# Expert tiles with a fixed copy of the first matrix as the stationary side

### Which function is being tuned?

```python
xt = x.reshape(T, D)                      # 8192 x 128, after a layer norm
tok2exp, weights = ...                    # one expert and one gate for each token
for e in range(E):                        # E = 8
    gate = jnp.where(tok2exp == e, weights, 0.0)
    h = jax.nn.gelu(xt @ W1[e], approximate=False) @ W2[e]    # 128 -> 256 -> 128
    out = out + gate[:, None] * h
```

### What was edited?

ScalarE copies the tile's first matrix from the dynamic address to a fixed buffer with two places. TensorE takes its two halves of 128 columns as the stationary side and the turned tile as the moving side, so h comes out with its 256 features on the partitions, in two halves. Gelu then writes what the second product reads; the turn of h and VectorE's copy are gone. The second product of tile n-2 follows the first product of n-1 in step n. ScalarE loads the offset from the tile table too.

```diff
-        ph = [banks[i][:, 0:FF] for i in (2, 3)]
-        pg = [banks[i][:, 0:2 * P].rearrange("p (f n) -> p f n", f=2) for i in (4, 5)]
+        ph = [banks[i][:, 0:2 * P].rearrange("p (f n) -> p f n", f=2) for i in (2, 3)]
-        hs = s.sb("hs", [P, 2, FF])
+        w1t = s.sb("w1t", [P, 2, FF])
...
-            for n in range(NT + 4):
+            for n in range(NT + 2):
                 if n < NT:
                     pe.wait_ge(xn_ready, n + 1)
                     nc.tensor.transpose(px[n % 2], xn[:, n % 2, :], m.ident[:, :]).then_inc(xt_ready, 1)
-                i = n - 4
+                i = n - 1
+                if 0 <= i < NT:
+                    pe.wait_ge(w1_copied, i + 1)
+                    pe.wait_ge(xt_copied, i + 1)
+                    for f in range(2):
+                        last = nc.tensor.matmul(ph[i % 2][:, f, :], w1t[:, i % 2, P * f:P * f + P], xt[:, i % 2, :],
+                                                start=True, stop=True)
+                    last.then_inc(h_ready, 1)
+                i = n - 2
                 if i >= 0:
-                    pe.wait_ge(ht_copied, i + 1)
+                    pe.wait_ge(gelu_ready, i + 1)
+                    wait(pe, o_ready, i - 1)
                     for f in range(2):
                         last = nc.tensor.matmul(py[i % 2], ht[:, i % 2, f, :],
                                                 w2_flat[:, D * f:][:, bass.ds(weights[i], D)], start=(f == 0), stop=(f == 1))
                     last.then_inc(y_ready, 1)
-                i = n - 1
-                if 0 <= i < NT:
-                    pe.wait_ge(xt_copied, i + 1)
-                    nc.tensor.matmul(ph[i % 2], xt[:, i % 2, :], w1_flat[:, bass.ds(weights[i], FF)],
-                                     start=True, stop=True).then_inc(h_ready, 1)
-                i = n - 2
-                if 0 <= i < NT:
-                    pe.wait_ge(gelu_ready, i + 1)
-                    for f in range(2):
-                        last = nc.tensor.transpose(pg[i % 2][:, f, :], hs[:, i % 2, P * f:P * f + P], m.ident[:, :])
-                    last.then_inc(turned, 1)
                 if n < NT:
                     weights[n] = pe.value_load(m.tile_weights[0:1, n:n + 1], min_val=0, max_val=(E - 1) * FF)
...
+            act.wait_ge(w_loaded, 32)
+            act.wait_ge(tiles_done, 1)
+            first_matrices = w1[:, :, :].rearrange("p e n -> p (e n)")
             for n in range(NT + 1):
                 if n < NT:
+                    weight = act.value_load(m.tile_weights[0:1, n:n + 1], min_val=0, max_val=(E - 1) * FF)
+                    wait(act, h_ready, n - 1)
+                    nc.scalar.activation(w1t[:, n % 2, :], first_matrices[:, bass.ds(weight, FF)], ACT.Copy).then_inc(w1_copied, 1)
                     act.wait_ge(xt_ready, n + 1)
-                    wait(act, h_ready, n - 1)
                     nc.scalar.activation(xt[:, n % 2, :], px[n % 2], ACT.Copy).then_inc(xt_copied, 1)
                 i = n - 1
                 if i >= 0:
                     act.wait_ge(h_ready, i + 1)
-                    wait(act, turned, i - 1)
-                    nc.scalar.activation(hs[:, i % 2, :], ph[i % 2], ACT.Gelu).then_inc(gelu_ready, 1)
+                    wait(act, y_ready, i - 1)
+                    nc.scalar.activation(ht[:, i % 2, :, :], ph[i % 2], ACT.Gelu).then_inc(gelu_ready, 1)
...
-            for n in range(NT + 5):
+            for n in range(NT + 3):
...
-                i = n - 5
+                i = n - 3
                 if i >= 0:
                     at = i % RING
                     dve.wait_ge(y_ready, i + 1)
...
-                i = n - 3
-                if 0 <= i < NT:
-                    dve.wait_ge(turned, i + 1)
-                    wait(dve, y_ready, i - 1)
-                    nc.vector.tensor_copy(ht[:, i % 2, :, :], pg[i % 2]).then_inc(ht_copied, 1)
```

More of the change, by code:

```diff
@@ L1034, in routing_and_experts @@
         w_loaded, xn_ready, xt_ready, xt_copied = (s.sem("e_" + n) for n in ("w_loaded", "xn_ready", "xt_ready", "xt_copied"))
-        h_ready, gelu_ready, turned, ht_copied = (s.sem("e_" + n) for n in ("h_ready", "gelu_ready", "turned", "ht_copied"))
+        h_ready, gelu_ready, w1_copied = (s.sem("e_" + n) for n in ("h_ready", "gelu_ready", "w1_copied"))
         y_ready, o_ready = s.sem("e_y_ready"), s.sem("e_o_ready")
@@ L1262, in _ @@
             weights = {}
-            w1_flat = w1[:, :, :].rearrange("p e n -> p (e n)")
             w2_flat = w2[:, :, :, :].rearrange("p e f n -> p (e f n)")
-            for n in range(NT + 4):
+            for n in range(NT + 2):
                 if n < NT:
```

### What did one profiled run look like?

The page is one execution under the profiler, slowest core; times in us unless marked ns, Lnnn a source line. Parts: engine busy times, 40 slices in busy tenths (PEclk is TensorE's granted clock), DMA queues, the critical chain, the costliest instruction groups (busy, mean ns, idle before and its releaser), DMA issues. The chain is left out here.

```text
span 993.8 us, 21365 instructions
## 1 busy us (share of the span) xinstructions
PE 850.4 (86%) x6963; PEld 633.0 (64%) x6963; DVE 702.0 (71%) x1592; ACT 496.3 (50%) x945; POOL 397.7 (40%) x656
## 2 busy tenths in 40 slices
PE   4999999999999877899999999999952269808995
PEld 2667667776776556677777777777741126707884
DVE  4788888887888654787888788887735783405774
ACT  3665556555655324556666666566522634003442
POOL 5221123112220044466554444553221206774775
PEclk9999999999999978799999999999975579958998
DMA  4800000000000066000010000000003001213331
GB/s 131 191 15 20 11 11 11 21 11 11 11 0 1 1 113 103 30 23 12 25 40 21 21 21 21 21 11 1 2 1 102 1 1 45 76 54 81 104 97 43
DMA packets 46679, 37.57 MB, mean 38 GB/s; under 512 B 6922, under 2 KB 40077, under 8 KB 46368
## 3 DMA queue, kind: packets, MB, share of 16 engines
q1 hardware_dynamic: 42528, 29.27, 11.9%
q0 software_dynamic: 3808, 7.47, 2.3%
q10 hardware_dynamic: 288, 0.13, 0.1%
HBM read 20.15 MB, written 12.70 MB: 33 GB/s over the span
## 5 line engine op out<-in xcount | busy, mean ns | idle before, releaser
L906 DVE TENSOR_REDUCE self_mx<-self_sc 128x16 f32<-128x1024 f32 x64 | 78.4, 1224 | 31.6 <-PE self_sc L504 31.1
L380 POOL TENSOR_SCALAR kx<-self_kt,gmask,bkg 128x512 f32<-128x512 f32 x32 | 24.3, 768 | 173.7 <-ACT self_kt L749 173.7
L797 ACT ACTIVATE cross_pts<-cross_pt 128x512 f32<-128x512 f32 x128 | 69.0, 589 | 49.2 <-PE cross_pt L519 49.1
L797 ACT ACTIVATE self_pts<-self_pt 128x512 f32<-128x512 f32 x128 | 68.8, 590 | 42.8 <-PE self_pt L519 42.4
L906 DVE TENSOR_REDUCE cross_mx<-cross_sc 128x16 f32<-128x1024 f32 x64 | 78.3, 1224 | 10.1 <-PE cross_sc L504 6.1
L913 DVE TENSOR_TENSOR self_sh<-self_sc,self_mx 128x1024 f32<-128x1024 f32 x64 | 78.3, 1224 | 6.8
L913 DVE TENSOR_TENSOR cross_sh<-cross_sc,cross_mx 128x1024 f32<-128x1024 f32 x64 | 78.2, 1222 | 4.7
L1192 POOL DMA_INDIRECT out_dram<-orow,row x63 | 62.0, 984 | 31.4 <-DVE orow L1485 18.0
L519 PEld LDWEIGHTS cross_pt<-consts,cross_sh 128*128 128x128 f32 x512 | 57.9, 142 | 22.6 <-issue 22.1
L519 PE MATMUL cross_pt<-consts,cross_sh 128*128 128x128 f32 x512 | 68.0, 276 | 4.5 <-DVE cross_c L934 3.1
L1187 POOL DMA_INDIRECT sorted_rows<-rows,slots x56 | 53.9, 963 | 43.8 <-DVE slots L1454 27.1
(11 more groups left out here) (281 smaller groups left out, 1995.1 us busy)
## 6 DMA issues: line engine op xcount, KB each, us to landing
sorted_rows<-pad SPq DMA_DIRECT2D x1, 4158.0 KB, 20.1
self_xin<-x_tiles_dram SPq DMA_DIRECT2D x16, 256.0 KB, 2.7
cross_xin<-x_rows_dram SPq DMA_DIRECT2D x16, 256.0 KB, 2.9
row<-sorted_rows SPq DMA_DIRECT2D x31, 132.0 KB, 2.3
ctxt<-ctx SPq DMA_DIRECT2D x62, 64.0 KB, 2.4
cross_ct<-ctx_turned_dram SPq DMA_DIRECT2D x11, 256.0 KB, 2.6
w<-w_dram SPq DMA_DIRECT2D x2, 1024.0 KB, 6.5
early<-ctx_turned_dram SPq DMA_DIRECT2D x5, 256.0 KB, 6.5
```

The source lines that it names most:

```text
L380: nc.gpsimd.tensor_scalar(m.kx[:, fu, :, g, :], keys_of(f).rearrange("p (b k) -> p b k", b=UB), m.gmask[:, g:g + 1], m.bkg[:, n_att, g:g + ...
L797: nc.scalar.activation(pts[:, c % 2, jj, :, :], pt[:, jj, :, :], ACT.Exp).then_inc(exp_ready, 1)
L906: nc.vector.tensor_reduce(mx[:, c % 2, :], scores_of(c), AX.X, ALU.max).then_inc(max_ready, 1)
```

### How fast was the old version?

| | |
|---|---|
| median of 3 runs | 993.15 us (992.96 to 993.52) |
| the profiled execution's own time | 995.61 us |
| its span in the profile | 993.8 us |
| PE busy over the span | 850.4 us (86%) |
| DVE busy | 702.0 us (71%) |
| ACT busy | 496.3 us (50%) |
| POOL busy | 397.7 us (40%) |
| chain that ended last | POOL out_dram L1192 |

### What did the forecast say?

The prediction took GpSimd's scatters to pace the expert tiles, the last scatter ending the kernel. First output 1.9 us earlier, some 0.5 us lost again, left 1.4 us: 993.15 - 1.4 = 991.75, so 991.7 us, range 989.8 to 996.5.

### Did it help?

Run time stayed within half a per cent, down by 0.16%.

The changed kernel takes 992.12 us (median of 20 runs, 990.52 to 994.32) against 993.67 us for the kernel before in 20 runs (991.88 to 995.91), which includes the three runs of the table above: ratio 0.9984, 95% interval [0.9977, 0.9991], 1.6 us less.

A forecast was written before the change was run, and what follows sets the result against it.

The forecast's parts named there:

- GpSimd sets the pace: Expert tiles at the kernel's end: GpSimd's scatters, 0.983 us each, set the pace at 1.303 us a tile.
- The shorter start: Way to the first scatter: second product at step 2 instead of 4, first output at 902.0, 1.9 us earlier.
- what GpSimd loses again: First expert tiles: they come at about 2 us until the clock rises, so some 0.5 us is lost again.
- the forecast gain of 1.4 us: Whole kernel: what is left of the 1.9 us earlier first output after the 0.5 us GpSimd loses.
- ScalarE's step: Expert tiles: matrix copy about 0.38 us, other copy 0.277, Gelu 0.38, together 1.04 us a tile, below 1.303.
- The rival that the prediction named: Load waits for ScalarE to drain: 1.40 us a tile, 4.8 us added, 997.9 us; slower by over 0.2% had 0.24.
- TensorE close behind, what it saves is off the path: Expert tiles: TensorE is close behind GpSimd, but what it or VectorE saves per tile is off the path.

### Why was the prediction right, and which step inside it missed?

**The cause of the outcome.** In the expert tiles GpSimd's scatters set the pace, before and after: 63 scatters take 80.8 us from first start to last start in both kernels, at a median spacing of 1.29 us. With every second scatter left out, the kernel before took 5.3 us less and the changed kernel 6.3 us less, so the scatters were the limit in both. What the change takes from TensorE and VectorE per tile therefore can't reach the end. What does reach it is the start: from the first normalization to the first scatter it was 7.92 us before and is 5.87 us now, because the turn and VectorE's copy are gone and the second product comes at step 2 instead of 4. 2.05 us are won and 0.57 us given back at the second scatter; 1.6 us were measured (992.12 against 993.67 us, ratio 0.9984 [0.9977, 0.9991], which is 0.9 to 2.3 us). The changed kernel with the longer skew put back (and the two more buffers for h that it needs), nothing else, had its first scatter at 8.02 us again and took 1.0014 [1.0004, 1.0025] of the time of the kernel before: the gain lies in the skew that the removed stages made possible, not in the removed work.

**GpSimd sets the pace: right.** The prediction read it from the spacing of the scatters and from 40 gaps put down to issue. After the change it is the same picture: `issue: 10.7, 35` under the scatters' line, and of the 27 gaps that are put down to VectorE's output 25 are about 0.30 us long like the others, so they were no real waits; the two real ones are the first two. The shares on the page would have misled: GpSimd is busy 40% of the span and TensorE 86%, but in this stage the scatter of 0.98 us and the 0.30 us behind it leave no room. On the length of the scatter, the Trainium skill, "DMA: Bandwidth & Descriptors", section "Latency and other measured facts", gives about 1 us until the first byte of a transfer whose descriptors GpSimd writes itself, and puts it down to that writing; the 0.98 us that the engine is held by one scatter are of that size.

**The shorter start: right.** The prediction put the first output tile 1.9 us earlier; counted from the first normalization it came 2.06 us earlier (6.72 us before, 4.66 us now). It said that the two products take about 1.0 us each at the low clock; each took 1.06 us, the second starting 0.86 us after the first. It took 2 us between the first tiles; the first two outputs were 1.92 us apart (900.74 and 902.66 us). It took 0.5 us for what GpSimd loses again; it lost 0.57 us (1.86 us between the first two scatters instead of 1.29). That the forecast gain of 1.4 us and the measured 1.6 us agree so closely is in part luck. In the two profiled executions all 2.05 us reached the end, because the kernel before lost 0.9 us at two late scatters near its end, which the prediction did not reckon with, and the spread of the runs is several times 0.2 us.

**ScalarE's step: wrong, without effect on the time.** The prediction gave ScalarE 1.04 us a tile, with the load of the register behind Gelu and nothing for what follows the load. The load (0.278 us on ScalarE's queue) did run behind Gelu. But load, address arithmetic and start of the copy take 0.64 us together and Gelu covers only 0.38, so the copy of the matrix starts 0.25 us after Gelu has ended; with a second load put in, 0.48 us. The copy itself lasts 0.42 us, not 0.38. On the other side neighbouring operations of ScalarE overlap by about 0.1 us (the copy lasts 0.42 us, the next operation starts 0.32 us after it), and this twice a tile, which the sum of durations left out. The errors partly cancelled: ScalarE's own step is 1.11 us, and 1.15 to 1.20 us with what it waits for TensorE, still below 1.29 us. The rival that the prediction named (the load waits until ScalarE has drained, 1.40 us a tile, 997.9 us) was wrong in its mechanism, as the load does not wait, and in its size: it put 0.36 us behind Gelu where 0.25 are seen, and left out the overlap of 0.2 us.

**TensorE close behind, what it saves is off the path: right, and less is saved than it looks.** With every second scatter left out, a tile took 1.21 us in the kernel before and 1.18 us in the changed one, and TensorE was busy without a break in both; in the changed one Gelu starts 0.04 us after TensorE has ended h. So TensorE, not ScalarE's new work, is the next limit, and even without GpSimd the change would be worth only 0.02 to 0.03 us a tile. TensorE had nine passes over the array a tile before and has nine after: the product with the first matrix went from two passes of 256 columns to four of 128, and the two turns fell away. In the kernel before the passes follow each other every 0.11 us, those of 256 columns every 0.22 us, 1.21 us in all. In the changed kernel they also follow every 0.11 us, but the turn of the next tile starts 0.16 to 0.19 us after the pass before it and the first product pass 0.16 us after the turn, which takes back a good part of what the fewer columns save. The trace has TensorE's register instructions for the next tile end just ahead of that turn; that they cause it was not tested.

**What stays open.** The kernel with the longer skew put back was slower than the kernel before by more than its start explains. Its profile has the 1.8 us: a row load came 2.3 us late, TensorE stood still for 2.0 us, its clock fell to 0.50 for about three tiles, and three scatters were late. Its normalizations waited 9.4 us for rows in 905 to 975 us, against 3.4 us in the changed kernel and 4.2 us in the kernel before. Whether other executions do the same is not known. Nor is it known whether the 1.06 us that the profile of the changed kernel was ahead before its first expert tile is more than the spread between executions.

### What carries over to other kernels?

Find the engine that paces the stage, by its start-to-start spacing in that stage and not by its share of the span; work taken from any other engine there is worth only what it takes from the way to that engine's first operation. Such a gain comes once, at the start; here the second tile still came at the pace of TensorE's low clock (1.06 us for a product instead of 0.61) and gave back 0.57 us. When work is moved to an idle engine, take the operation's spacing instead of its duration, and count all register work in front of a dynamic address, not the load alone: here 0.64 us to the start of the operation, less what the operation before it covers. And before an engine is called the next limit, compare its starts with the ends of its inputs: where operations overlap, a list of waits can hide that each one starts 0.04 us after another engine's result.

### What did the runs show of the hardware?

- A register load from an SBUF table took 0.278 us (median of 63) on ScalarE's queue and 0.303 us on TensorE's. All instructions that read the table, in the kernel after (ns min/median/max, first and last start):

```profile
L1317 ACTq TENSOR_LOAD <-tile_weights x63: 273/278/493, 849.6 to 974.2; - x63
L1285 PEldq TENSOR_LOAD <-tile_weights x63: 296/303/497, 896.6 to 975.2; - x63
```

  On ScalarE the load itself ran beside Gelu, and load and arithmetic together (0.64 us from Gelu's start to the copy's) left a gap of 0.25 us behind it. On TensorE, in the kernel before, the next tile's weights were loaded 0.05 us behind the last ones (941.22 after 941.17 us), so nothing of it showed there. The Trainium skill, "DMA: Bandwidth & Descriptors", section "Latency and other measured facts", gives about 600 ns as the floor of a tensor_load; here it took half of that, and the measurement decides.
- A copy of 128x256 from SBUF to SBUF on ScalarE took 0.42 us, Gelu of 128x256 from PSUM 0.38 us.
- At the low clock four passes of 128 columns took 1.06 us, at the high one 0.61 us; the granted clock in the kernel after, by stretches of 10 us (busy us of each engine with counts, then the clock, DMA share and GB/s):

```profile
890.00:900.00 10.00, 2.99 (x13) 2.74 (x14) 1.29 (x4) 1.80 (x7) 1.98 (x3) 0.50 0.39 102
900.00:910.00 10.00, 9.71 (x68) 8.87 (x67) 4.42 (x15) 7.04 (x23) 5.96 (x6) 0.88 0.18 49
910.00:920.00 10.00, 10.00 (x77) 9.19 (x78) 5.28 (x18) 7.58 (x25) 7.56 (x9) 1.00 0.38 105
```

  0.50 is 1.2 GHz and 1.00 is 2.4 GHz: TensorE had stood still for 31 us before its first turn at 896.57 us, and from 902.41 us on its passes take the short time. In the kernel with the longer skew put back the clock also fell in the middle of the tiles: TensorE waited 1.98 us for a row load, and in 938 to 940 us 0.50 was granted, where 1.00 had been granted before the wait.
